# Side work of a transformer layer's routing moved between engines, and the second expert layer regrouped

## The chip, the cores and the metric

The kernel runs on one core of one Trainium2 chip. The metric is the device time of one execution in microseconds (us). Engines are named as the profile names them: PE is TensorE (PEld its weight loads), DVE is VectorE, ACT is ScalarE, POOL is GpSimd, SP is SyncE, which only issues DMAs here.

## The reference

One transformer layer on X, 4 batches of 1024 tokens with 128 features, computed as four residual steps. All parameters differ from zero and one in general.

```python
x = L0_attn_a_hidden_state                                    # (4, 1024, 128)
x = x + attn_a(layernorm(x))   # 16 heads of 8, rotary, banded: each block of 64 sees itself and the block before
x = x + ffn(layernorm(x))      # 8 experts, 2 per token
x = x + attn_b(layernorm(x))   # 8 heads of 64, full softmax over 1024 keys
x = x + ffn(layernorm(x))      # the same experts again

def attn_b(x):
    ...
    attn = softmax(einsum('bihd,bjhd->bhij', q, k) * scale)
    o = einsum('bhij,bjhd->bihd', attn, v).reshape(b, s, V_DIM)
    y = layernorm(o @ W_out + b_out, ln_gamma, ln_beta)
    return (y + x) * RSQRT2

def ffn(x):
    xn = layernorm(x) * gamma + beta
    scores, idx = top_k(softmax(xn @ Wr + br), 2)
    full = [relu(xn @ W1[e] + b1[e]) @ W2[e] + b2[e] for e in range(8)]
    c = relu(b1) @ W2 + b2
    return x + sum(scores * (full[idx] - c[idx] + c.sum(0)))
```

## The kernel before

X (`X`, 128 x 32 x 128 in f32) stays on chip as 32 token tiles of 128 tokens; a chunk is four token tiles (`TPC`), so there are eight chunks (`NCH`). The program is a row of stages with a barrier between them: banded attention, first routing and expert layer (`mixture` as stage f1m), then for the second half `full_prepare` (bp), `full_heads` (bh) and `mixture` again (f2m). Matmul operands are kept as pairs of f16 numbers, a high part and a low part, in place of one f32 number.

**full_prepare** normalises X by chunks, stores X plus its normalised form times the square root of one half, turns it for PE and splits the weights. POOL computes the inverse deviations, then waits for two small DVE operations on the gain and the bias (L2007 and the next line, behind a wait for the last constants), adds the bias `b2` to the eight chunks of X (L1948), and last splits one weight (L1953).

**full_heads** runs 32 units, one batch and head each, batch by batch. In a unit PE computes the projections of a later unit, the row maxima's scores (L2158), the scores again as keys by queries (L2174 to L2179), the product with V (L2203) and the sums (L2211); ACT does the exponentials (L2302) and the high parts (`hi`, L2286, L2293); DVE the low parts (L2377), the row maxima (L2383), and for the unit before the reciprocal of the sums (L2390) and the scaling (L2396); POOL adds up the eight exponential tiles, one copy add (L2101) and six more adds (L2104). In the last unit DVE adds them up. The order on each engine is written out by hand in the function `unit(u)` of each engine.

Beside this run the side stages of class `Late`, chunk by chunk, which take the heads' output through the output projection, its layer norm, the residual, the second layer norm and the routing. `OUT_AT[c]` names the unit in which chunk c starts. `chunks(u, k)` are those that stand k units after their start: at 0 PE's `output` and DVE's `out_stats`; at 1 POOL's `out_rstd`, DVE's `out_shift`, ACT's `normalise`, DVE's `out_add` and `stats_of`; at 2 POOL's `scales`, DVE's `shift_x`, ACT's `norm_x` and `high`; at 3 DVE's `low` (L1771), POOL's `add_normed` (L1656), PE's `turn` and ACT's `turn_out`; at 4 PE's `logits` and DVE's `take_logits`. The last two chunks (`LAST_CHUNKS`) do the same inside the expert layer, at slot tiles counted from `LAST_AT[c]`.

Tokens go to experts by groups of token tiles (`Plan`): a group with n token tiles has n+7 slot tiles of 256 rows (`GTILES`), first slot tiles are `GBASE`. DVE's `choose` (L1798 to L1815) picks each token's two experts, PE's `ranks` counts, DVE's `place` (L1831 to L1859) turns counts into slots; POOL then writes each token's normalised row to its two slots in DRAM by indirect DMA (`scatter`, L1662). `CHOOSE_AT`, `PLACE_AT` and `SCATTER_AT` say in which unit this is done, `LAST_GROUPS`, `LAST_CHOICE`, `LAST_PLACE` and `LAST_SCATTER` at which slot tile of the expert layer.

**mixture** runs over the 53 slot tiles in order. SP loads, for tile m, the weights of its expert (L1192, ring of 6) and its rows (L1203, ring of 8); the first load of a group waits for all of the group's scatters, and the first weights of a group for its placing. PE, ACT and DVE compute the two layers; ACT evicts y (L1304) and stores it. POOL's queue holds the remaining scatters with the last two chunks' POOL steps between them, then for each group 2n indirect gathers (L1272), each waiting for all of the group's stored y. Group 0 is weighed on POOL (L1241, L1245), the others on DVE (L1405), and SP writes the sets of tiles out (L1227).

Every semaphore wait stands in the queue of the engine that waits, so all that is queued behind it waits too. The scatter waits for `placed`, `norm_x` for its shift, the loads for `scattered`:

```python
        pool.wait_ge(self.placed, g + 1)              # scatter
...
                    if row == 0:                          # load
                        sp.wait_ge(scattered[g], 2 * GROUPS[g][1] * 16)
```

## Time and profile before

| | us |
|---|---|
| median of three runs | 1792.45 |
| lowest and highest | 1785.5, 1793.74 |
| the profiled execution's own time | 1787.88 |
| its span in the profile | 1786.1 |
| mean granted TensorE clock in it | 0.898 |

The profile shows one execution. Times are us from the start of the span unless ns is said. Of a timeline row the first number is the start, the second the duration, then engine, line, operation, output and inputs by the program's names, shape and type; xN says how many like instructions in a row it holds, and the bracket is the idle time of the engine before it and what ended it. A window row gives the window, its length, the busy time of PE, PE's weight loads, DVE, ACT and POOL with the number of instructions, the granted clock of TensorE as a share of full speed, the busy share of the DMA engines and GB/s. A wait row names the waiting engine, its line and what it waited for, then the total in us, how many times, and the longest.

### The profile page before, as it was taken

The numbers are of one execution on the slowest core, as the hardware profiler recorded it, in microseconds if no ns is written. First come the engines' busy times: TensorE is split into PE (matmuls) and PEld (weight loads), VectorE is DVE, ScalarE is ACT, GpSimd is POOL, SyncE is SP. The second block draws the span as 40 slices with busy tenths as digits, with TensorE's granted clock in tenths as the row PEclk, the third lists the DMA queues.
The fourth block names the chain that finished last, engine by engine and source line by source line (L and its number), as shares of the span: only waits on it lengthen the run. The fifth ranks groups of instructions, "written<-read, shape, count | busy, mean of one in ns | idle before, by whom it ended". The sixth has DMA issues, their size and how long they took to land. (4 is left out here: it accounts for less than half of the span.)

```text
span 1786.1 us, 35491 instructions
## 1 busy us (share of the span) xinstructions
PE 1379.1 (77%) x11891; PEld 758.6 (42%) x11891; DVE 1341.4 (75%) x2610; ACT 990.9 (55%) x2248; POOL 1153.2 (65%) x839
## 2 busy tenths in 40 slices
PE   4658888451999804899999898999999879388891
PEld 2346676351988702222223222322223212278891
DVE  6979999673776736677778887888787878477873
ACT  1369999450777602455555564556555545176670
POOL 5577677256770745477777676778886765363656
PEclk9889999755999956899999999999999989699996
DMA  4325000207797620101001110111011100358882
GB/s 144 87 64 191 0 0 0 85 16 226 245 319 220 196 57 12 24 21 24 21 20 23 24 24 13 27 30 27 18 30 24 24 12 13 113 170 261 270 260 84
DMA packets 102250, 152.83 MB, mean 86 GB/s; under 512 B 25064, under 2 KB 70632, under 8 KB 101608
## 3 DMA queue, kind: packets, MB, share of 16 engines
q1 hardware_dynamic: 77800, 117.92, 22.9%
q0 software_dynamic: 8192, 16.79, 3.0%
q10 hardware_dynamic: 16128, 16.46, 2.7%
q8 instruction: 73, 1.20, 0.3%
q14 instruction: 57, 0.47, 0.1%
HBM read 89.22 MB, written 35.55 MB: 70 GB/s over the span
## 5 line engine op out<-in xcount | busy, mean ns | idle before, releaser
L2104 POOL TENSOR_TENSOR bh_Es<-bh_Es,bh_E 128x1024 f32<-128x1024 f32 x186 | 461.8, 2483 | 78.3 <-ACT bh_E L2302 62.4
L2302 ACT ACTIVATE bh_E<-bh_psS 128x512 f32<-128x512 f32 x512 | 277.9, 594 | 245.6 <-PE bh_psS L2179 240.6
L2203 PE MATMUL bh_psO<-bh_E,bh_V 128*64 128x512 f32 x1024 | 279.5, 625 | 0.0
L2383 DVE TENSOR_REDUCE bh_Mx<-bh_psA 128x1 f32<-128x512 f32 x352 | 233.1, 686 | 36.5 <-PE bh_psA L2158 21.2
L2174 PE MATMUL bh_psS<-bh_QH,bh_KH 128*128 128x512 f16 x512 | 195.3, 392 | 5.5 <-ACT bh_E L2302 1.7
L2179 PE MATMUL bh_psS<-bh_QL,bh_K 128*128 128x512 f16 x512 | 193.5, 388 | 4.4 <-ACT bh_QL L2293 0.4
L460 POOL TENSOR_TENSOR a_Qx<-band_Q,band_headm 128x1024 f16<-128x1024 f16 x64 | 121.2, 1894 | 58.8 <-PE a_psS L621 58.8
L495 ACT ACTIVATE a_E<-a_psS,a_nb 128x128 f32<-128x128 f32 x512 | 148.9, 401 | 8.2 <-DVE a_nb L534 8.2
L2101 POOL TENSOR_TENSOR bh_Es<-bh_E 128x1024 f32<-128x1024 f32 x31 | 73.1, 2358 | 120.6 <-ACT bh_E L2302 120.6
L2377 DVE SCALAR_TENSOR_TENSOR bh_QL<-bh_psA,full_bkq,bh_KH 128x512 f16<-128x512 f32 x64 | 47.9, 749 | 111.3 <-ACT bh_KH L2286 103.2
L2383 DVE TENSOR_REDUCE bh_Mx<-bh_psO 128x1 f32<-128x512 f32 x160 | 109.7, 686 | 18.8 <-PE bh_psA L2158 17.8
L2174 PEld LDWEIGHTS bh_psS<-bh_QH,bh_KH 128*128 128x128 f16 x512 | 47.5, 98 | 141.6 <-issue 59.9
L2390 DVE RECIPROCAL bh_rden<-bh_psA 128x512 f32<-128x512 f32 x32 | 107.1, 3348 | 0.0
L1272 POOL DMA_INDIRECT f1m_got<-scratch_y,f_slot x64 | 68.0, 1062 | 60.1 <-DMA scratch_y<-f1m_ysb 41.2
L534 DVE TENSOR_REDUCE a_nb<-a_psS 128x4 f32<-128x512 f32 x128 | 88.1, 689 | 22.6 <-PE a_psS L621 22.6
L1356 DVE CAST f1m_Hh<-f1m_R 128x512 f16<-128x512 f32 x106 | 50.7, 479 | 69.1 <-ACT f1m_R L1297 67.2
L1297 ACT ACTIVATE f2m_R<-f2m_psZ,f2m_wbuf 128x256 f32<-128x256 f32 x212 | 83.3, 476 | 25.0 <-PE f2m_psZ L1433 16.9
L1297 ACT ACTIVATE f1m_R<-f1m_psZ,f1m_wbuf 128x256 f32<-128x256 f32 x212 | 83.5, 475 | 23.8 <-PE f1m_psZ L1433 23.8
L1662 POOL DMA_INDIRECT scratch_xs<-late_XS,late_slot x64 | 69.1, 1079 | 41.6 <-DVE late_seen L1859 24.4
L2286 ACT ACTIVATE bh_KH<-bh_psA,full_bkq 128x512 f16<-128x512 f32 x64 | 44.0, 687 | 88.6 <-PE bh_psA L2129 88.5
L1272 POOL DMA_INDIRECT f2m_got<-scratch_y,late_slot x64 | 67.6, 1056 | 35.1 <-issue 18.9
L501 ACT ACTIVATE a_Th<-a_psT 128x512 f16<-128x512 f32 x128 | 78.7, 615 | 19.5 <-PE a_psT L631 17.6
(425 smaller groups left out, 4251.0 us busy)
## 6 DMA issues: line engine op xcount, KB each, us to landing
f1m_wbuf<-scratch_wblk SPq DMA_DIRECT2D x53, 514.0 KB
f2m_wbuf<-scratch_wblk SPq DMA_DIRECT2D x53, 514.0 KB
bh_QH<-bh_KH SPq DMA_DIRECT2D x64, 128.0 KB
f1m_xs<-scratch_xs SPq DMA_DIRECT2D x53, 128.0 KB, 4.6
scratch_y<-f1m_ysb ACTq DMA_DIRECT2D x53, 128.0 KB
f2m_xs<-scratch_xs SPq DMA_DIRECT2D x53, 128.0 KB
scratch_y<-f2m_ysb ACTq DMA_DIRECT2D x53, 128.0 KB
bh_K<-bh_KH SPq DMA_DIRECT2D x32, 128.0 KB
```

Of the source, the lines that this page charges most:

```text
L460: nc.gpsimd.tensor_tensor(Qx[:, j].rearrange("p (g h) q -> p g h q", h=4), Q4[:, :, None, ds(WIN * n, WIN)].broadcast_to([P, 4, 4, WIN]), ...
L495: ins = nc.scalar.activation(E[:, j, 4 * a + p, :], psS[j][a][:, p, :], ACT.Exp, bias=nb[:, j, 4 * a + p:4 * a + p + 1])
L534: nc.vector.tensor_reduce(nb[:, j, 4 * a:4 * a + 4], psS[j][a][:], AX_X, ALU.max, negate=True).then_inc(max_done, 1)
L1272: nc.gpsimd.indirect_dma_start(out=got[:, k, t, :], out_offset=None, in_=scr[f"y{g}"][0:GTILES[g] * TS, :], in_offset=IOA(ap=slot[:, k, t: ...
L1297: ins = A.activation(R[:, h, f, :], psZ[h][a][:, i, :], ACT.Relu, bias=bias[:, s, f:f + 1], scale=1.0 / WS)
L2104: engine.tensor_tensor(Es[:], Es[:], E[:, t, :], ALU.add).then_inc(summed, 1)
L2174: nc.tensor.matmul(score_bank(u, t, a)[:], KH[:, s, t * P:(t + 1) * P], QH[:, s, a * HALF:(a + 1) * HALF], start=True, stop=False)
L2179: nc.tensor.matmul(score_bank(u, t, a)[:], K1[:, s, t * P:(t + 1) * P], QL[:, s, a * HALF:(a + 1) * HALF], start=False, stop=True).then_in ...
L2203: ins = nc.tensor.matmul(psO[s][DB * a:DB * (a + 1), :], V[:, s, t, :], E[:, t, a * HALF:(a + 1) * HALF], start=(t == 0), stop=(t == KT - 1))
L2302: nc.scalar.activation(E[:, t, a * HALF:(a + 1) * HALF], score_bank(u, t, a)[:], ACT.Exp, scale=SCALE_B).then_inc(exp_done, 1)
L2383: V_.tensor_reduce(Mx[:, i // 2, i % 2:i % 2 + 1], row_bank(u % 2, i), AX_X, ALU.max).then_inc(max_done, 1)
L2390: V_.reciprocal(rden[:], psA[:, 0]).then_inc(recip_done, 1)
```

## The change

Seven things are done. The addition of `b2` to X and the two small gain operations leave `full_prepare`: the gains are set by DVE at the start of `full_heads`, the addition becomes POOL's `add_shift` in unit `OUT_AT[c]` of each chunk, in unit 31 for the last two chunks. `out_shift` and `shift_x` become small POOL operations at the end of `out_rstd` and inside `scales`; DVE negates the means for them. `scales` has more operations, since the second normalisation is now one scale and one shift (`zscale`, `zshift`) applied to X, and X's own update another (`xscale`, `xshift`). `low` moves from four DVE operations to one POOL operation; POOL's `add_normed` is replaced by ACT's `add_x`, four operations after the last exponential of the +2 unit. The units in which chunks, choosing, placing and scattering stand are new, and so are the places of the last two chunks in the expert layer. `PLAN2` has groups of 16, 12 and 4 token tiles, with 23, 19 and 11 slot tiles, and 1, 3 and 2 sets to write out. In `mixture`, in both expert layers, SP issues the loads of a group's first tiles three tiles ahead of the group (`AHEAD`), not when a ring slot comes free.

```diff
-PLAN2 = Plan((8, 16, 8), (1, 4, 4))
+PLAN2 = Plan((16, 12, 4), (1, 3, 2))
...
+AHEAD = 3
...
+        def loads_at(m):
+            when = lambda i: max(0, i - XRING + 1, 0 if i < GTILES[0] else GBASE[group_of(i)[0]] - AHEAD)
+            return [i for i in range(N) if when(i) == m]
...
-                for m in range(XRING):
-                    load(m)
-                for m in range(N):
-                    if m >= 1 and m + WRING - 1 < N:
+                for i in loads_at(0):
+                    load(i)
+                for m in range(1, N):
+                    if m + WRING - 1 < N:
                         weights(m + WRING - 1)
-                    if m >= 1 and m + XRING - 1 < N:
-                        load(m + XRING - 1)
+                    for i in loads_at(m):
+                        load(i)
...
-                            if t == ADD_BEFORE[c]:
-                                late.add_normed(nc, pool, X, c)
+                            if t == LOW_BEFORE[c]:
+                                late.low(nc, pool, c)
...
-LAST_AT = {NCH - 2: 0, NCH - 1: 3}
-LAST_GROUPS = (2,)
-LAST_CHOICE, LAST_RANKS, LAST_PLACE = {2: (11, 12, 13)}, {2: 14}, {2: (15, 16, 17)}
-OUT_AT = {0: 9, 1: 11, 2: 17, 3: 19, 4: 25, 5: 26}
-CHOOSE_AT = {0: 15, 1: 30}
-PLACE_AT = {0: 16, 1: 31}
-SCATTER_AT = {17 + t: (t,) for t in range(8)}
-LAST_SCATTER = tuple(range(8, 32))
-RSTD_BEFORE = {NCH - 2: 9, NCH - 1: 15}
-SCALES_BEFORE = {NCH - 2: 14, NCH - 1: 18}
-ADD_BEFORE = {NCH - 2: 17, NCH - 1: 21}
+LAST_AT = {NCH - 2: 0, NCH - 1: 9}
+LAST_GROUPS = (1, 2)
+LAST_CHOICE, LAST_RANKS, LAST_PLACE = {1: (7, 7, 8), 2: (17, 18, 19)}, {1: 9, 2: 20}, {1: (10, 10, 11), 2: (21, 22, 23)}
+OUT_AT = {0: 9, 1: 11, 2: 17, 3: 18, 4: 25, 5: 27}
+CHOOSE_AT = {0: 22}
+PLACE_AT = {0: 23}
+SCATTER_AT = {24 + i: (2 * i, 2 * i + 1) for i in range(8)}
+LAST_SCATTER = tuple(range(16, 32))
+RSTD_BEFORE = {NCH - 2: 16, NCH - 1: 16}
+SCALES_BEFORE = {NCH - 2: 16, NCH - 1: 18}
+LOW_BEFORE = {NCH - 2: 16, NCH - 1: 21}
...
+    def add_shift(self, nc, pool, X, c):
+        tiles = slice(TPC * c, TPC * (c + 1))
+        nc.gpsimd.tensor_tensor(X[:, tiles, :], X[:, tiles, :], self.b2[:, None, :].broadcast_to([P, TPC, D]),
+                                ALU.add).then_inc(self.x_shifted, 1)
...
     def out_rstd(self, nc, pool, c):
...
+        pool.wait_ge(self.rstd_ready, c + 1)
+        nc.gpsimd.tensor_tensor(self.shift[:], self.neg[:], self.rstd[:], ALU.mult).then_inc(self.shift_ready, 1)
...
+        G.tensor_tensor(self.xscale[:, i], self.r1[:], self.onec[:], ALU.add)
+        G.tensor_tensor(self.xshift[:, i], self.xneg[:], self.r1[:], ALU.mult)
...
+        G.tensor_tensor(self.zscale[:, i], self.r1[:], self.r2[:], ALU.mult)
+        G.tensor_tensor(self.zshift[:, i], self.xshift[:, i], self.r2[:], ALU.mult).then_inc(self.scaled, 1)
...
+    def low(self, nc, pool, c):
+        tiles = slice(TPC * c, TPC * (c + 1))
+        pool.wait_ge(self.xs_hi, c + 1)
+        nc.gpsimd.tensor_tensor(self.XS[:, tiles, 1, :], self.z[:], self.XS[:, tiles, 0, :], ALU.subtract).then_inc(self.xs_lo, 1)
...
+    def add_x(self, nc, act, X, c):
+        act.wait_ge(self.scaled, c + 1)
+        for j in range(TPC):
+            t = TPC * c + j
+            ins = nc.scalar.activation(X[:, t, :], X[:, t, :], ACT.Identity,
+                                       bias=self.xshift[:, c % 2, j:j + 1], scale=self.xscale[:, c % 2, j:j + 1])
+        ins.then_inc(self.x_done, 1)
...
-                pool.wait_ge(b2_set, 2)
-                for c in range(NCH):
-                    tiles = slice(TPC * c, TPC * (c + 1))
-                    pool.wait_ge(added, c + 1)
-                    nc.gpsimd.tensor_tensor(X[:, tiles, :], X[:, tiles, :], b2[:, None, :].broadcast_to([P, TPC, D]),
-                                            ALU.add).then_inc(x_shifted, 1)
-                pool.wait_ge(x_shifted, NCH)
...
-                dve.wait_ge(consts_loaded, CONSTS_LOADED)
-                nc.vector.tensor_scalar(late.g2[:], gb[:], RSQRT2, None, ALU.mult).then_inc(b2_set, 1)
-                nc.vector.tensor_scalar(b2[:], bb[:], RSQRT2, None, ALU.mult).then_inc(b2_set, 1)
...
                     exp(u, 7)
+                    for c in chunks(u, 2):
+                        late.add_x(nc, act, X, c)
                     if n + 1 < U:
                         hi(n + 1, 0)
...
-                    for c in chunks(u, 1):
-                        late.out_shift(nc, dve, c)
-                    for c in chunks(u, 2):
-                        late.shift_x(nc, dve, c)
-                    for c in chunks(u, 3):
-                        late.low(nc, dve, c)
...
                 low(0, 0)
+                V_.tensor_scalar(late.g2[:], gb[:], RSQRT2, None, ALU.mult)
+                V_.tensor_scalar(late.b2[:], bb[:], RSQRT2, None, ALU.mult).then_inc(gains_set, 1)
                 low(0, 1)
...
                     for c in chunks(u, 3):
-                        late.add_normed(nc, pool, X, c)
+                        late.low(nc, pool, c)
+                    for c in chunks(u, 0):
+                        late.add_shift(nc, pool, X, c)
+                    if last:
+                        for c in LAST_CHUNKS:
+                            late.add_shift(nc, pool, X, c)
...
                 pool.wait_ge(set_up, 4)
+                pool.wait_ge(gains_set, 1)
```

## Rows read from the trace of the kernel before

**Rows 1.** The page, part 1: busy us, share of the span, instructions.

```profile
PE 1379.1 (77%) x11891; PEld 758.6 (42%) x11891; DVE 1341.4 (75%) x2610; ACT 990.9 (55%) x2248; POOL 1153.2 (65%) x839
```

**Rows 2.** Windows: length, busy us of each engine (instructions), granted clock, DMA.

```profile
754.18:937.05 182.87, 176.71 (x812) 48.53 (x808) 141.55 (x186) 106.19 (x185) 137.88 (x56) 1.00 0.10 24
937.05:1319.96 382.91, 352.87 (x1800) 106.05 (x1796) 320.04 (x496) 219.60 (x400) 294.45 (x155) 0.98 0.10 24
1319.96:1510.38 190.42, 166.10 (x828) 48.43 (x824) 154.79 (x231) 99.40 (x181) 133.09 (x69) 0.94 0.09 21
1012.45:1043.49 31.04, 24.52 (x113) 6.75 (x109) 26.89 (x40) 15.88 (x29) 20.55 (x12) 0.89 0.08 18
1342.82:1368.24 25.42, 24.38 (x150) 8.46 (x146) 19.56 (x35) 12.71 (x23) 17.17 (x7) 1.00 0.09 22
```

**Rows 3.** Timeline of DVE, then POOL, unit from 1012.45: start, duration, engine, line, operation.

```profile
1017.62 5.38 DVE L1771 SCALAR_TENSOR_TENSOR late_XS<-late_u,late_r,late_XS 128x128 f16<-128x128 f32 x4
...
1017.62 4.96 POOL L2104 TENSOR_TENSOR bh_Es<-bh_Es,bh_E 128x1024 f32<-128x1024 f32 x2
```

**Rows 4.** Waits of PE, that unit and 1097.29 to 1319.96: total, times, longest.

```profile
PE bh_psO L2158 <- DVE bh_Mx L2383: 6.2, 2, 5.8
...
PE bh_psA L2211 <- POOL bh_Es L2104: 0.9, 1, 0.9
```

**Rows 5.** Preparation's end: timelines of POOL and DVE, and a wait of DVE.

```profile
684.64 11.59 POOL L1948 TENSOR_TENSOR X<-X,bp_b 128x512 f32<-128x512 f32 x8
696.31 2.12 POOL L1953 TENSOR_TENSOR full_wkql<-bp_wkqB,full_wkqh 128x1024 f16<-128x1024 f32 x1
...
693.37 1.75 DVE L2016 TENSOR_TENSOR late_wol<-bp_woutB,late_woh 128x512 f16<-128x512 f32 x1
695.04 0.28 DVE L2020 TENSOR_TENSOR late_bob<-late_bob,bp_psC 128x128 f32<-128x128 f32 x1
...
DVE late_g L2007 <- DMA full_bb<-in_lnbB: 4.4, 1, 4.4
```

**Rows 6.** Waits of SP in the second expert layer.

```profile
SPq L1203 <- DMA scratch_xs<-late_XS,late_slot: 18.2, 1, 18.2
```

**Rows 7.** Timeline of POOL in the second expert layer.

```profile
1636.06 0.96 POOL L1662 DMA_INDIRECT scratch_xs<-late_XS,late_slot  x1 [24.35 <-DVE late_seen L1859]
...
1659.36 0.99 POOL L1272 DMA_INDIRECT f2m_got<-scratch_y,late_slot  x1 [0.30 <-issue]
...
1683.95 4.36 POOL L1241 TENSOR_TENSOR f2m_got<-f2m_got,late_gate 128x1024 f32<-128x1024 f32 x2 [4.03 <-DMA f2m_got<-scratch_y,late_slot]
1688.39 5.16 POOL L1245 TENSOR_TENSOR X<-X,f2m_got 128x1024 f32<-128x1024 f32 x2
...
1774.41 0.94 POOL L1272 DMA_INDIRECT f2m_got<-scratch_y,late_slot  x1 [0.30 <-issue]
```

**Rows 8.** Lines: one group of POOL; count, busy us, mean ns, idle before.

```profile
L1656 POOL TENSOR_TENSOR X<-X,late_u 128x512 f32<-128x512 f32 x8 | 10.2, 1277 | 0.0
```

**Rows 9.** Timeline of DVE, unit 31: first and last of 23 operations and reciprocal.

```profile
1525.46 0.27 DVE L1831 TENSOR_REDUCE late_m<-late_pr 128x16 f32<-128x128 f32 x1
...
1530.71 3.35 DVE L2390 RECIPROCAL bh_rden<-bh_psA 128x512 f32<-128x512 f32 x1
```

**Rows 10.** Timeline of POOL from unit 24 into unit 25.

```profile
1322.82 0.98 POOL L1662 DMA_INDIRECT scratch_xs<-late_XS,late_slot  x1
...
1325.10 15.62 POOL L2104 TENSOR_TENSOR bh_Es<-bh_Es,bh_E 128x1024 f32<-128x1024 f32 x6
1343.17 2.36 POOL L2101 TENSOR_TENSOR bh_Es<-bh_E 128x1024 f32<-128x1024 f32 x1 [2.45 <-ACT bh_E L2302]
```

**Rows 11.** Timeline of ACT: y copies of tiles 11 and 23, second layer.

```profile
1609.89 0.39 ACT L1304 ACTIVATE f2m_ysb<-f2m_psY 128x256 f32<-128x256 f32 x1 [0.22 <-PE f2m_psY L1451]
...
1654.12 0.38 ACT L1304 ACTIVATE f2m_ysb<-f2m_psY 128x256 f32<-128x256 f32 x1 [0.22 <-PE f2m_psY L1451]
```

**Rows 12.** The page, part 6: one DMA, KB each, us to landing.

```profile
f1m_xs<-scratch_xs SPq DMA_DIRECT2D x53, 128.0 KB, 4.6
```

More of the change, by code:

```diff
@@ L1239, in weigh_outputs @@
                     pool.wait_ge(gathered[0][0], 2 * n * 16)
+                    if late is not None:
+                        pool.wait_ge(late.x_done, (t0 + n) // TPC)
                     for k in range(2):
@@ L1394, in _ @@
                 if late is not None:
-                    dve.wait_ge(late.u_added, NCH)
+                    dve.wait_ge(late.x_done, NCH)
                 for g in range(1, NG):
@@ L1656, in add_normed @@
-        nc.gpsimd.tensor_tensor(X[:, tiles, :], X[:, tiles, :], self.u[:], ALU.add).then_inc(self.u_added, 1)
+        pool.wait_ge(self.xs_hi, c + 1)
+        nc.gpsimd.tensor_tensor(self.XS[:, tiles, 1, :], self.z[:], self.XS[:, tiles, 0, :], ALU.subtract).then_inc(self.xs_lo, 1)
     def scatter(self, nc, pool, t, k):
@@ L1728, in out_stats @@
             ins = V.bn_aggr(self.mv[:, j, :], self.stats[:, j, :])
-        ins.then_inc(self.stats_ready, 1)
-    def out_shift(self, nc, dve, c):
-        dve.wait_ge(self.rstd_ready, c + 1)
-        nc.vector.scalar_tensor_tensor(self.shift[:], self.mv[:, :, 0], -1.0, self.rstd[:], ALU.mult, ALU.mult).then_inc(self.shift_ready, 1)
+        ins.then_inc(self.aggregated, 1)
+        dve.wait_ge(self.aggregated, c + 1)
+        V.tensor_scalar(self.neg[:], self.mv[:, :, 0], -1.0, None, ALU.mult).then_inc(self.stats_ready, 1)
     def out_add(self, nc, dve, X, c):
@@ L1756, in stats_of @@
             ins = V.bn_aggr(self.xmv[:, j, :], self.xstats[:, j, :])
-        ins.then_inc(self.xstats_ready, 1)
-    def shift_x(self, nc, dve, c):
-        dve.wait_ge(self.r1_ready, c + 1)
-        if c >= 2:
-            dve.wait_ge(self.u_ready, c - 1)
-        nc.vector.scalar_tensor_tensor(self.xshift[:, c % 2], self.xmv[:, :, 0], -1.0, self.r1[:, c % 2], ALU.mult, ALU.mult).then_inc(self.xshift_ready, 1)
-    def low(self, nc, dve, c):
-        dve.wait_ge(self.xs_hi, c + 1)
-        for j in range(TPC):
-            t = TPC * c + j
-            ins = nc.vector.scalar_tensor_tensor(self.XS[:, t, 1, :], self.u[:, j, :], self.r2[:, c % 2, j:j + 1], self.XS[:, t, 0, :],
-                                                 ALU.mult, ALU.subtract)
-        ins.then_inc(self.xs_lo, 1)
+        ins.then_inc(self.xaggregated, 1)
+        dve.wait_ge(self.xaggregated, c + 1)
+        V.tensor_scalar(self.xneg[:], self.xmv[:, :, 0], -1.0, None, ALU.mult).then_inc(self.xstats_ready, 1)
     def take_logits(self, nc, dve, bank, c):
@@ L2352, in unit @@
                     exp(u, 7)
+                    for c in chunks(u, 2):
+                        late.add_x(nc, act, X, c)
                     if n + 1 < U:
@@ L2412, in unit @@
                         norm(u - 1)
-                    for c in chunks(u, 1):
-                        late.out_shift(nc, dve, c)
-                    for c in chunks(u, 2):
-                        late.shift_x(nc, dve, c)
-                    for c in chunks(u, 3):
-                        late.low(nc, dve, c)
                     if more:
@@ L2447, in _ @@
                 low(1, 0)
+                dve.wait_ge(gains_set, 1)
                 for u in range(U):
@@ L2476, in _ @@
                 G.memset(late.epsc[:], EPS)
+                G.memset(late.onec[:], 1.0)
                 pool.wait_ge(set_up, 1)
```

81 lines of the change are left out of this document (37 added, 44 removed).

## The prediction

> **What bounds the kernel now.** I read the engine totals first [rows 1]: PE works 77% of the span, VectorE (DVE) 75%, GpSimd (POOL) 65%. That average hides three stages, so next come the stretches [rows 2], cut at the starts of L2390, the reciprocal that each attention unit does once. The eight units of the first stretch hold no side work and take 182.87/8 = 22.86 us each, with PE busy for 176.71 us of 182.87 at granted clock 1.00: there PE is the bound. The 15 units to 1319.96 take 382.91 us, 40.0 more than 15 plain ones. The seven to 1510.38 take 190.42, 30.4 more, at clock 0.94. So 70 us of the stage is paid for side work. The costliest is a "+3" unit, three units after a chunk's output projection: 31.04 us, 8.2 over plain, at clock 0.89. Its engine rows name the cause [rows 3]: the four operations of `low` (L1771) hold DVE for 5.38 us from the very moment, 1017.62, at which POOL begins 4.96 us of adds. Row maxima queue behind `low`, and PE waits 5.8 us for them in one piece [rows 4]. Until 1320, POOL is hardly ever the last: the same view gives 0.9 us of PE waiting for it, in one unit of about ten.
>
> In the preparation POOL is the last engine: eight shifts of X take 11.59 us ahead of the 2.12 us weight split that ends it, while DVE's last operation is at 695.04, after a wait of 4.4 us for a bias load at L2007 [rows 5]. In the second expert layer SP stands 18.2 us for the scatters of group 1, with the weights of later tiles behind it in its queue [rows 6]; the end is a POOL chain of scatters, gathers and weighing [rows 7].
>
> **The change, part by part.** *Preparation.* The shifts and the two small gains leave it. POOL then starts its weight split at about 684.64, if its input is there, and ends 11.59 earlier. DVE loses its 4.4 us wait, which alone lets it end at 691, and by estimate up to 4 us more that POOL's two-input adds cost it (one 128x512 subtraction took 1.75 us beside them [rows 5]), so it ends near 687 too. I take **-11.5** (bounds -7.5, if DVE recovers only its wait, and -13). The gain operations move to DVE's start of the next stage, beside the first projections; POOL's wait for them ends before its first add has input: nothing.
>
> *Units 9 to 23.* `low`, `out_shift` and `shift_x` leave DVE; the shifts become tiny POOL operations, `low` one 128x512 POOL subtraction, and X's update moves from a POOL add to four ACT operations. The first scatters move from these units to later ones; two of the three groups of choosing and ranking go elsewhere. What is left over plain, per chunk: the output projection 2.56 us (a unit that holds it and little else takes 25.42 [rows 2]), four times, 10.2; in the +2 units POOL's longer `scales` and ACT's `add_x`, which stands just ahead of the next unit's `hi`, 1.5 by estimate, four times, 6.0 (bounds 0 and 2.6, two of POOL's 1.28 us adds [rows 8]); in the +3 units the PE transposes, 0.6, four times, 2.4; POOL late in units 19 and 20, which hold two chunks' work, 2.9; choosing and placing 16 tiles in units 22 and 23, where each takes about 5 us of DVE, as placing did from 1525.46 to 1530.71 [rows 9], mostly beside PE's work: 4.5 for the two (bounds 0 and 10). Sum 26.0 against 40.0: **-14**. `low` on POOL costs there what the `add_normed` did that it replaces, 1.28 us [rows 8], and nothing waits for it within the unit.
>
> *Units 24 to 30.* Here the 32 scatters of the 16-tile first group stand, four to a unit, where unit 24 had two and later ones none. Unit 24 shows POOL's chain [rows 10]: first add 2.36 (as the next unit's), two scatters 2.28 in all, six adds 15.62 back to back, then 2.45 idle until the next unit's first add. That idle time is the only slack. About half of it, by estimate, is the way back through PE's sums and the next exponentials and can't be filled. Two more scatters (+2.3) use up the other half, so POOL becomes the bound at 22.86 + 2.3 - 1.2 = about 24.0 us. On top come the side operations that can't hide on a full POOL: add_shift 1.45 (11.59/8) twice, out_rstd with its shift 1.6 twice, `scales` 3.0 twice, `low` 1.28 twice: 14.7. Seven units: 168.0 + 14.7 = 182.7 against 190.42: **-7.5** (bounds -18, if POOL runs ahead while ACT delivers, and +10, if POOL's lateness adds to PE's slower clock). What is late next is PE at its sums, L2211, which waits for POOL's last add.
>
> *Unit 31.* Placing 16 tiles stood between the last sums and the last reciprocal [rows 9]. It moves into the expert layer: **-5.2**.
>
> *Second expert layer.* Groups of 16, 12 and 4 keep 53 slot tiles. Group 0's tokens are all scattered when the stage begins; group 1 is chosen inside it, at tile 11, whose y copy came at 1609.89 [rows 11]. Group 1's 24 scatters follow at 1.46 us each (16 took 23.3 us [rows 7]), 35 us, with `scales`, `low` and the rest between them: about 1651, and group 1's first tile is number 23, whose copy came at 1654.12 [rows 11]. Two stalls: ACT's norm_x of the last chunk stands behind `scales`, which stands behind four scatters that wait for the placing, about 7 us; and the loads of group 1 come just too late, about 8 us. The old stall at tile 15, about 7 us of PE, goes. The loads now issue three tiles ahead and not seven, so SP blocks later: its 18.2 us [rows 6] would be some 9. Tile 23 comes near 1662 in the old trace's time, and group 2 is placed near 1664. Then POOL: 8 scatters 11.7, 32 gathers at 1.285 (16 took 20.56 [rows 7]) 41.1, landing 4.0, weighing twice the old 4.36 + 5.16, 19.0, and 32 more gathers 41.1, so the last one starts at 1779.6; the old one started at 1774.41. **+5** (bounds -8, with neither stall, and +17). PE isn't last: 29 tiles at the old 3.69 us from 1664 is 1771.
>
> In the first expert layer only the time of the loads changes: three tiles, 11 us by the same 3.69, are left for a 128 KB load, whose issue to landing took 4.6 us there [rows 12]. I take nothing (bounds -1 and +3).
>
> Sum: -11.5 - 14 - 7.5 - 5.2 + 5 = **-33 us**. Made against the profiled execution, 1787.88 us (span 1786.1), that is 1755. The median of the runs shown, 1792.45, stands 4.6 above it, so the changed kernel's median should be near 1760.
>
> **A rule against the change.** In the +3 unit `low` and POOL's adds ran side by side, 5.38 and 4.96 us from the same start [rows 3]. The Trainium skill, "SBUF — State Buffer", Who interferes with whom, says that a DVE instruction with two SBUF inputs contends with a GpSimd instruction that reads SBUF; these two rows agree. "Perfetto Trace Analysis" in the Trainium skill, Optimizing Scalar/DVE Operations, adds that moving work between the two might therefore not help; that is the second rival.
>
> **The rivals.** *Slower by the clock.* Full POOL units make PE stand over 3 us at L2211 in units 19, 20 and 24 to 30. Where PE stood for 5.8 us [rows 4], its clock was 0.89 and the unit 8.2 over plain [rows 2]. Nine units at 8.2 are 73.8, against 25.6 for them in my sum (22.7 and 2.9): +48, **1808**. For it: POOL's slack in unit 24 was 2.45 [rows 10]. Against: a gap in which POOL, not PE, is the bound hides the slow clock behind POOL's adds. It decides from gaps of about 3 us in most of these units. Chance 0.08.
> *Work moved, not saved.* The operations moved to POOL still hold up DVE, and through the row maxima PE, so that the units keep their 70 us; only the preparation and unit 31 gain: -11.5 - 5.2 + 5 = -12, **1780**. For it [rows 3]; against it, the row maxima and the reciprocal read one input each, and that from PSUM, so only the few two-input operations are exposed. Chance 0.22, on both sides of the 0.5% line.
> *The expert layer without stalls.* Scatters and placing are quick enough: -8 in place of +5, **1747**. Chance 0.12.
> *The boundary is worse.* Group 1's loads, three tiles ahead, leave PE and ACT idle for longer, and the double weighing holds the gathers: +17 in place of +5, **1772**. Chance 0.10.
>
> **How the numbers follow.** Forecast 1760, chance 0.48; its own range is 1748 to 1771. A measurement of this kernel can tell about 0.5%, 9 us, from no change. Faster takes the forecast, the stall-free and the bad-boundary cases, and half of the second rival: 0.81. The same: 0.11. Slower: the clock rival, 0.08. The range of 8 in 10 runs from 1742 to 1787: it takes in the bounds of the unit and expert stages, and leaves out the clock rival and the best case's tail.
>
> **What would show it.** Right: the first reciprocal of the heads comes some 11 us earlier; no unit in which L2383 holds PE for 5 us; +3 units of units 9 to 23 under 25 us; L2211 waiting for POOL in units 24 to 30, each of 24 to 27 us; the last reciprocal right behind the last sums; in the expert layer one ACT stall near tile 12 and one PE stall near tile 21 to 23, and a last gather about 5 us later after the stage's start. Wrong: units 24 to 30 at 30 us with the clock below 0.9, or DVE's two-input operations at over twice their plain durations beside POOL's new ones, or PE last in the expert layer.

## The result, and the profile after

| | before | after |
|---|---|---|
| median, us | 1789.75 (four runs) | 1761.17 (four runs) |
| lowest to highest | 1785.5 to 1793.74 | 1759.98 to 1763.86 |
| span of the profiled execution | 1786.1 | 1759.1 |

The ratio is 0.9843, with a 95% interval of 0.9813 to 0.9872: faster, by more than the 0.5% that can be told from no change. The forecast was 1760 in a range of 1742 to 1787.

The page's first lines of the changed kernel. Against [rows 1] DVE is busy for 21.4 us less, ACT for 6.6 and POOL for 9.9 us more; the four engines together for only 4 us less, and so most of the gain isn't work that went away.

```profile
span 1759.1 us, 35483 instructions
PE 1379.9 (78%) x11891; PEld 762.4 (43%) x11891; DVE 1320.0 (75%) x2562; ACT 997.5 (57%) x2256; POOL 1163.1 (66%) x880
```

The stretches of the changed kernel, again cut at the starts of the reciprocal, answer to [rows 2]: units 1 to 8, 9 to 23, 24 to 30, then unit 12 alone, unit 27 alone, and unit 31.

```profile
740.76:924.09 183.33, 176.63 (x812) 48.53 (x808) 141.65 (x185) 106.20 (x185) 137.83 (x56) 1.00 0.10 24
924.09:1290.17 366.08, 350.47 (x1820) 106.20 (x1816) 304.81 (x480) 224.46 (x408) 289.75 (x167) 1.00 0.10 23
1290.17:1475.06 184.89, 159.45 (x790) 46.63 (x792) 148.55 (x207) 97.99 (x177) 162.28 (x107) 0.95 0.11 28
998.20:1022.58 24.38, 23.61 (x116) 6.82 (x113) 22.91 (x36) 16.05 (x29) 20.13 (x13) 1.00 0.12 27
1366.00:1395.21 29.21, 26.85 (x148) 8.83 (x146) 20.25 (x35) 16.27 (x31) 24.91 (x21) 0.91 0.11 28
1475.06:1491.64 16.58, 16.53 (x72) 4.06 (x68) 14.56 (x12) 7.51 (x13) 5.83 (x6) 0.90 0.04 16
```

Units 9 to 23 take 366.08 us, not 382.91, at clock 1.00, not 0.98; unit 12, 31.04 us before, takes 24.38. Units 24 to 30 take 184.89 against 190.42. The first reciprocal comes at 740.76 against 754.18. The waits of PE in units 9 to 23, and below in units 24 to 30, answer to [rows 4]:

```profile
PE bh_psO L2154 <- DVE bh_Mx L2381: 7.0, 15, 0.7
...
PE bh_psA L2207 <- POOL bh_Es L2100: 0.2, 1, 0.2
...
PE bh_psA L2207 <- POOL bh_Es L2100: 16.5, 6, 4.2
PE bh_psA L2154 <- DVE bh_rden L2388: 3.8, 1, 3.8
PE bh_psO L2154 <- DVE bh_Mx L2381: 3.6, 8, 0.7
```

The first row of the same view of units 24 to 30 before the change:

```profile
PE bh_psO L2158 <- DVE bh_Mx L2383: 21.0, 12, 7.0
```

No row maximum holds PE for more than 0.7 us any more. In its place, in the later units, PE waits for POOL's last add, up to 4.2 us, and once, in unit 24, for DVE's reciprocal. The preparation's end on POOL, with the first operation of the next stage, answers to [rows 5]:

```profile
679.83 2.55 POOL L1951 TENSOR_TENSOR full_wkql<-bp_wkqB,full_wkqh 128x1024 f16<-128x1024 f32 x1
688.07 0.15 POOL L2474 MEMSET bh_ones<- 128x64 f32 x1 [5.69 <-POOLq L83]
```

And POOL in the second expert layer, which begins at 1500.02 (before: 1539.08), answers to [rows 7]: first scatter of group 1, first of group 2, first gather, weighing, first gather of group 1, last gather.

```profile
1577.51 1.03 POOL L1680 DMA_INDIRECT scratch_xs<-late_XS,late_slot  x1 [13.40 <-DVE late_seen L1866]
...
1631.16 0.96 POOL L1680 DMA_INDIRECT scratch_xs<-late_XS,late_slot  x1 [16.06 <-DVE late_seen L1866]
...
1642.32 0.99 POOL L1282 DMA_INDIRECT f2m_got<-scratch_y,late_slot  x1 [0.31 <-issue]
...
1688.48 7.88 POOL L1251 TENSOR_TENSOR f2m_got<-f2m_got,late_gate 128x2048 f32<-128x2048 f32 x2 [4.38 <-DMA f2m_got<-scratch_y,late_slot]
1696.44 9.46 POOL L1255 TENSOR_TENSOR X<-X,f2m_got 128x2048 f32<-128x2048 f32 x2
1706.05 1.25 POOL L1282 DMA_INDIRECT f2m_got<-scratch_y,late_slot  x1 [0.15 <-issue]
...
1748.73 0.95 POOL L1282 DMA_INDIRECT f2m_got<-scratch_y,late_slot  x1 [0.30 <-issue]
```

The layer takes 259.1 us to the end, where it took 247.0. Summed by stage, each length read from the two traces:

| stretch | before | after | difference | predicted |
|---|---|---|---|---|
| up to the first reciprocal | 754.18 | 740.76 | -13.4 | -11.5 |
| units 1 to 8 | 182.87 | 183.33 | +0.5 | 0 |
| units 9 to 23 | 382.91 | 366.08 | -16.8 | -14 |
| units 24 to 30 | 190.42 | 184.89 | -5.5 | -7.5 |
| unit 31 (to the last reciprocal) | 20.33 | 16.58 | -3.8 | -5.2 |
| last reciprocal to the expert layer | 8.37 | 8.38 | 0 | 0 |
| second expert layer to the end | 247.02 | 259.08 | +12.1 | +5 |
| span | 1786.1 | 1759.1 | -27.0 | -33 |

The expert layer was mis-sized by 7 us. The other six rows came within 3 us, and their misses nearly cancel. The sum itself missed by 6 us; that the forecast came out only 1 us off is luck, since I had set it 4.6 above the sum, for the median of the three runs shown then.

### The profile page after: what moved, and what is told of

Its sections match the earlier page's. It is cut to its first block and busy times, and to the rows that moved or that the text cites. A ratio compares the mean times of both kernels' runs of the same rounds, so it can differ in the third digit from the quotient of the medians.

```text
span 1759.1 us, 35483 instructions
## 1 busy us (share of the span) xinstructions
PE 1379.9 (78%) x11891; PEld 762.4 (43%) x11891; DVE 1320.0 (75%) x2562; ACT 997.5 (57%) x2256; POOL 1163.1 (66%) x880
## 5 line engine op out<-in xcount | busy, mean ns | idle before, releaser
L2381 DVE TENSOR_REDUCE bh_Mx<-bh_psA 128x1 f32<-128x512 f32 x352 | 233.1, 686 | 26.8 <-PE bh_psA L2154 17.9
L2388 DVE RECIPROCAL bh_rden<-bh_psA 128x512 f32<-128x512 f32 x32 | 107.2, 3350 | 12.1 <-PE bh_psA L2207 12.1
L1368 DVE CAST f2m_Hh<-f2m_R 128x512 f16<-128x512 f32 x106 | 53.3, 503 | 63.5 <-ACT f2m_R L1307 62.1
L1455 PE MATMUL f2m_psY<-f2m_wbuf,f2m_Hh 128*128 128x128 f16 x424 | 77.3, 224 | 17.5 <-DVE f2m_Hl L1370 17.5
```

What stands on the lines that cost most here:

```text
L1368: V.tensor_copy(Hh[:, h, f], R[:, h, f]).then_inc(h_hi, 1)
L2381: V_.tensor_reduce(Mx[:, i // 2, i % 2:i % 2 + 1], row_bank(u % 2, i), AX_X, ALU.max).then_inc(max_done, 1)
L2388: V_.reciprocal(rden[:], psA[:, 0]).then_inc(recip_done, 1)
```

## The experiments

The theory was that the side work's move and the preparation carry the gain, that regrouping costs time, and that in units 24 to 30 POOL is the bound. Times below are medians; the kernel before had 1785.1 to 1789.8 in the four sets of runs, so a few us between sets mean little, and ratios are to the runs of the kernel before in the same set. The stages of the profiled executions are steadier: units 9 to 23 took 365.8 to 366.1 us in all six kernels whose code there is the changed kernel's.

**The moved side work alone.** The changed kernel with the old groups and the old timetable; the shorter preparation and the loads three tiles ahead stay in it:

```diff
-PLAN2 = Plan((16, 12, 4), (1, 3, 2))
+PLAN2 = Plan((8, 16, 8), (1, 4, 4))
...
-LAST_AT = {NCH - 2: 0, NCH - 1: 9}
+LAST_AT = {NCH - 2: 0, NCH - 1: 3}
...
-SCATTER_AT = {24 + i: (2 * i, 2 * i + 1) for i in range(8)}
+SCATTER_AT = {17 + t: (t,) for t in range(8)}
...
-LOW_BEFORE = {NCH - 2: 16, NCH - 1: 21}
+LOW_BEFORE = {NCH - 2: 17, NCH - 1: 21}
```

> The changed kernel with the groups 8, 16, 8 and the whole timetable of the kernel before (units of the chunks, of choosing, placing and scattering, places of the last chunks); the side work moved off DVE, the shift of X in the units and the loads three tiles ahead stay. Theory (the moved side work is the gain, regrouping costs time in units 24 to 30 and in the expert layer): preparation and first unit -13, units 9 to 23 about -15, units 24 to 30 about -16 since no scatters stand there, unit 31 nothing, expert layer -5 to +5: about 44 us faster than before, near 1744 to 1748, so faster than the changed kernel by some 15 us. Rival (the regrouping carries a part of the gain, because scatters one tile per unit and placing in unit 31 cost as much as they did): 20 to 28 us faster than before, level with the changed kernel or behind it.

1745.54 us, ratio 0.9774 (0.9749 to 0.9799): 42.6 us faster than before, and 15.6 faster than the whole change. Its windows, units 9 to 23 and 24 to 30:

```profile
923.31:1292.53 369.22, 348.35 (x1800) 105.47 (x1796) 312.56 (x481) 222.46 (x404) 301.78 (x179) 1.00 0.10 25
1292.53:1464.17 171.64, 159.64 (x834) 47.88 (x832) 144.06 (x224) 101.23 (x184) 139.25 (x83) 1.00 0.10 23
```

Units 24 to 30 take 171.64 us, 11.6 over plain, at clock 1.00, where the changed kernel takes 184.89. Its expert layer takes 249.2 us. The theory holds; the rival doesn't.

**The regrouping alone.** The kernel before with the groups and the timetable of the changed one:

```diff
-PLAN2 = Plan((8, 16, 8), (1, 4, 4))
+PLAN2 = Plan((16, 12, 4), (1, 3, 2))
...
-OUT_AT = {0: 9, 1: 11, 2: 17, 3: 19, 4: 25, 5: 26}
+OUT_AT = {0: 9, 1: 11, 2: 17, 3: 18, 4: 25, 5: 27}
...
-SCATTER_AT = {17 + t: (t,) for t in range(8)}
+SCATTER_AT = {24 + i: (2 * i, 2 * i + 1) for i in range(8)}
-LAST_SCATTER = tuple(range(8, 32))
+LAST_SCATTER = tuple(range(16, 32))
...
```

> The kernel before with the groups 16, 12, 4 and the timetable of the changed kernel, all side work left on DVE and POOL as it was, the shift of X in the preparation, the loads as before. Theory: preparation 0, units 9 to 23 0 to -4 (no scatters there, more placing), units 24 to 30 +5 to +10 (full POOL beside low on DVE), unit 31 -4, expert layer +8 to +14: 10 to 18 us slower than before. Rival (regrouping is a gain by itself): 5 to 10 us faster.

1804.5 us, ratio 1.0094 (1.0075 to 1.0114), 16.4 us slower. With -42.6 for the other part the two add to -26.2; together they give -28.6. The total was as expected, its parts weren't. Units 9 to 23 and 24 to 30:

```profile
935.20:1334.86 399.66, 361.25 (x1820) 107.91 (x1816) 325.22 (x496) 221.68 (x404) 282.06 (x143) 0.96 0.09 21
1334.86:1520.59 185.73, 161.16 (x790) 47.03 (x792) 145.69 (x216) 96.61 (x175) 158.66 (x96) 0.94 0.11 29
```

Units 9 to 23 grew by 16.8 us (expected 0 to -4), units 24 to 30 shrank by 4.7 (expected +5 to +10), and the expert layer took 257.5. Of the 16.8 us, 10.9 lie in units 20 and 21. The reason for these stands in the rows of `low` on DVE, with POOL beside it, in units 20 and 28:

```profile
1227.07 5.37 DVE L1771 SCALAR_TENSOR_TENSOR late_XS<-late_u,late_r,late_XS 128x128 f16<-128x128 f32 x4
...
1227.07 4.95 POOL L2104 TENSOR_TENSOR bh_Es<-bh_Es,bh_E 128x1024 f32<-128x1024 f32 x2
...
1443.84 1.13 DVE L1771 SCALAR_TENSOR_TENSOR late_XS<-late_u,late_r,late_XS 128x128 f16<-128x128 f32 x4
...
1444.07 1.03 POOL L1662 DMA_INDIRECT scratch_xs<-late_XS,late_slot  x1 [0.18 <-issue]
```

In unit 20 `low` and POOL's adds begin together, 1227.07, and it takes 5.37 us. In unit 28 POOL is issuing scatters, and the same four operations take 1.13. In the kernel before it was the other way round: scatters stood in units 17 to 24, none in unit 28, and `low` took 1.13 us in its unit 20 and 5.37 in its unit 28. So scatters that stand beside `low` in place of adds shield it. That raised the question what of `low` is dear.

**low back on DVE, as one operation.**

```diff
+                    for c in chunks(u, 3):                     # DVE, ahead of the row maxima
+                        late.low_dve(nc, dve, c)
...
-                    for c in chunks(u, 3):                     # POOL
-                        late.low(nc, pool, c)
...
+        nc.vector.tensor_tensor(self.XS[:, tiles, 1, :], self.z[:], self.XS[:, tiles, 0, :], ALU.subtract).then_inc(self.xs_lo, 1)
```

> The changed kernel with low in the units back on DVE, as one 128x512 operation between the scaling and the row maxima, where it stood before; POOL has nothing in its place, the last two chunks keep it on POOL. Theory (low on DVE beside POOL's adds is what made the +3 units dear): units 12, 14, 20, 21, 28 and 30 grow by 3 to 7 us each with PE waiting over 3 us for the row maxima at a clock of 0.9, in all 20 to 40 us slower than the changed kernel. Rival (the price came from four operations and from POOL's add of the normalised X at the same moment, both gone now): under 1.5 us per unit, in all less than 9.

1767.1 us, ratio 0.9888 (0.986 to 0.9916): 5.9 us slower than the changed kernel, and 6.2 in units 9 to 23 (372.27 us). The theory falls. One 128x512 operation on DVE beside POOL's adds, in units 12 and 14:

```profile
1003.03 2.27 DVE L1680 TENSOR_TENSOR late_XS<-late_z,late_XS 128x512 f16<-128x512 f32 x1
...
1051.98 0.94 DVE L1680 TENSOR_TENSOR late_XS<-late_z,late_XS 128x512 f16<-128x512 f32 x1
```

In units 20 and 21 it took 1.48 and 0.94 us. None is near 5.38 us [rows 3].

**low on DVE as four operations.** The same with one operation for each token tile:

```diff
-        nc.vector.tensor_tensor(self.XS[:, tiles, 1, :], self.z[:], self.XS[:, tiles, 0, :], ALU.subtract).then_inc(self.xs_lo, 1)
+        for j in range(TPC):
+            t = TPC * c + j
+            ins = nc.vector.tensor_tensor(self.XS[:, t, 1, :], self.z[:, j, :], self.XS[:, t, 0, :], ALU.subtract)
+        ins.then_inc(self.xs_lo, 1)
```

> As the run with low back on DVE, but as four 128x128 operations in a row and not one of 128x512. Theory (each two-input operation of DVE that meets POOL's row of adds can lose up to one add, so it is the number of operations that made low dear before): low takes 4 to 6 us in units 12 and 20 against 0.7 to 2.3 for the single one, PE waits over 3 us there, 8 to 20 us slower than the run with one operation. Rival (it was POOL's add of the normalised X, gone in both): within 3 us of the run with one operation.

1782.31 us, ratio 0.9979 (0.9963 to 0.9996): 15.2 us slower than with one operation, on the same data. `low` on DVE and POOL beside it in unit 12, and then in unit 28, where POOL issues scatters:

```profile
1006.94 4.63 DVE L1682 TENSOR_TENSOR late_XS<-late_z,late_XS 128x128 f16<-128x128 f32 x4
...
1006.31 4.91 POOL L2109 TENSOR_TENSOR bh_Es<-bh_Es,bh_E 128x1024 f32<-128x1024 f32 x2
...
1424.96 0.90 DVE L1682 TENSOR_TENSOR late_XS<-late_z,late_XS 128x128 f16<-128x128 f32 x4
...
1424.30 1.03 POOL L1689 DMA_INDIRECT scratch_xs<-late_XS,late_slot  x1 [0.16 <-issue]
```

4.63 us against POOL's adds, 0.90 beside scatters. Units 12, 14, 20 and 21 took 29.6, 28.1, 30.3 and 28.5 us, where with one operation they took 25.7, 24.4, 26.8 and 24.7, and units 9 to 23 in all 387.26 against 372.27. So it is the number of DVE's two-input operations that meet POOL's adds which makes the step dear (how, the last section shows). Of the 21 us that four operations cost over the changed kernel in units 9 to 23, 15 go when they are merged and 6 when the one is moved to POOL.

**The scatters spread into unit 31.**

```diff
-SCATTER_AT = {24 + i: (2 * i, 2 * i + 1) for i in range(8)}
+SCATTER_AT = {24: (0, 1), **{25 + i: (2 + i,) for i in range(6)}, 31: tuple(range(8, 16))}
```

> The changed kernel with the 16 tiles' scatters spread otherwise: two tiles in unit 24, one in each of units 25 to 30, eight in unit 31, where POOL stood idle for 18 us before the next stage. Theory (POOL is the bound in units 25 to 30): these six lose 2.5 us of POOL each and about 10 to 12 us in all, the end of unit 31 moves by 0 to 2: 8 to 12 us faster than the changed kernel. Rival (the units are held by DVE and PE, POOL merely looks full): within 3 us of the changed kernel.

1752.51 us, ratio 0.9811 (0.9789 to 0.9834): 8.7 us faster than the changed kernel. Units 24 to 30 take 176.25 us, 8.6 fewer, and PE's wait for POOL there falls from 16.5 to 7.7 us:

```profile
PE bh_psA L2207 <- POOL bh_Es L2100: 7.7, 5, 2.4
```

POOL was the bound of those units, as forecast. Unit 31 is 1.3 us shorter as well, but POOL issues scatters until 1488.7, 8 us behind the last reciprocal, and the expert layer begins 3.5 us later after that reciprocal than in the changed kernel.

**The last chunk's side steps earlier.**

```diff
-LAST_AT = {NCH - 2: 0, NCH - 1: 9}
+LAST_AT = {NCH - 2: 0, NCH - 1: 5}
...
-SCALES_BEFORE = {NCH - 2: 16, NCH - 1: 18}
-LOW_BEFORE = {NCH - 2: 16, NCH - 1: 21}
+SCALES_BEFORE = {NCH - 2: 16, NCH - 1: 16}
+LOW_BEFORE = {NCH - 2: 16, NCH - 1: 16}
```

> The changed kernel with the last chunk's side steps four tiles earlier (LAST_AT of chunk 7 is 5, not 9) and its scales and low on POOL ahead of the scatters that wait for the placing, not behind some of them. Theory (the expert layer is 7 us longer than I summed because chunk 7's steps stand at tiles 11 to 13, where DVE does them with the placing and ACT waits 5.4 us for scales behind four scatters): the stall of 15 us over tiles 12 to 14 falls below 6, the 24 scatters run unbroken and 4 us earlier, the expert layer is 7 to 11 us shorter than in the changed kernel. Rival (the loads of group 1 decide, whatever stands ahead of them): the stall near tile 21 grows by what tiles 12 to 14 give back, under 3 us in all.

First the place in the changed kernel: DVE, ACT and again DVE at tiles 11 to 13 of the expert layer.

```profile
1572.24 0.68 DVE L1760 TENSOR_TENSOR late_y<-late_y,late_g 128x512 f32<-128x512 f32 x1
...
1577.07 0.15 DVE L1866 COPY late_seen<-late_end 128x1 f32<-128x1 f32 x1
...
1581.14 0.39 ACT L1314 ACTIVATE f2m_ysb<-f2m_psY 128x256 f32<-128x256 f32 x1 [5.11 <-PE f2m_psY L1457]
1586.91 1.65 ACT L1698 ACTIVATE late_z<-X,late_zshift,late_zscale 128x128 f32<-128x128 f32 x4 [5.39 <-POOL late_zshift L1668]
1588.59 0.63 ACT L1705 ACTIVATE late_XS<-late_z 128x512 f16<-128x512 f32 x1
...
1591.30 1.67 ACT L1712 ACTIVATE X<-X,late_xshift,late_xscale 128x128 f32<-128x128 f32 x4
...
1590.05 0.43 DVE L1368 CAST f2m_Hh<-f2m_R 128x512 f16<-128x512 f32 x1 [8.22 <-ACT f2m_R L1307]
```

From 1572.24 to 1577.2 DVE does the last chunk's residual and statistics and the placing, with tile 12's work behind them; ACT then waits 5.39 us for `scales`, and with ACT's own steps DVE gets nothing for 8.22 us. The y copies of tiles 11 and 14 stand 24.7 us apart, where 9.2 is the steady time of three tiles. With the edit the kernel takes 1752.34 us, ratio 0.9825 (0.9792 to 0.9857), 8.8 us faster than the changed one; its expert layer takes 248.8 us, not 259.1. ACT's wait for `scales`, a new wait of PE, and the last gather:

```profile
ACT late_z L1698 <- POOL late_zshift L1668: 2.2, 1, 2.2
...
PE f2m_bank L1604 <- DVE late_seen L1866: 6.7, 1, 6.7
...
1739.26 0.94 POOL L1282 DMA_INDIRECT f2m_got<-scratch_y,late_slot  x1 [0.30 <-issue]
```

ACT's wait fell to 2.2 us and tiles 12 to 14 have no stall any more; but PE now waits 6.7 us, once, for the placing before the last chunk's turn, and tile 10's y copy comes 12.45 us after tile 9's. The stall moved and shrank: counted from the start of the layer, tile 14 is 5.7 us earlier than in the changed kernel and tile 21 10.2. The theory holds, net of that.

**The first group weighed on DVE.**

```diff
+FIRST_WEIGHED = 43
...
-                    if g == 0:
+                    if g == 0 and late is None:
                         weigh_outputs()
...
+                    for k in range(2):
+                        for r in range(2):
...
+                            V.scalar_tensor_tensor(X[:, t, :], got[:, k, t, :], gate[:, k, t:t + 1], X[:, t, :],
+                                                   ALU.mult, ALU.add).then_inc(weighed, 1)
...
                         side(m)
+                        weigh_two(m)
```

> The changed kernel with the weighing of group 0 in the second expert layer on DVE, 32 fused operations of 128x128, four after each tile from tile 43 on; POOL goes straight on to the gathers of group 1. Theory (the 17 us of weighing stand in the POOL chain that ends last, and hold DVE up at tile 43 too): POOL's last gather comes 10 to 14 us earlier, the kernel is 8 to 12 us faster than the changed one; PE's last y copy, at 235 us of the stage, comes 8 to 13 us earlier. Rival (with the weighing gone, the gathers wait for y just as long, or DVE's 32 operations delay the tiles): under 3 us.

1747.84 us, ratio 0.9785 (0.9757 to 0.9812): 13.3 us faster than the changed kernel by medians, 9.4 by spans; the expert layer, which began 3.1 us later in this execution, took 246.5 us and not 259.1. POOL's last gather of group 0, first of group 1, last of all:

```profile
1684.49 0.94 POOL L1283 DMA_INDIRECT f2m_got<-scratch_y,late_slot  x1 [0.30 <-issue]
1696.76 1.44 POOL L1283 DMA_INDIRECT f2m_got<-scratch_y,late_slot  x1 [11.32 <-DMA scratch_y<-f2m_ysb]
...
1739.31 0.94 POOL L1283 DMA_INDIRECT f2m_got<-scratch_y,late_slot  x1 [0.30 <-issue]
```

The last gather comes 9.4 us earlier, 12.6 counted from the start of the layer. POOL has no weighing any more and now waits 11.32 us for y: the 17.3 us of weighing gave way to that wait in part, as the rival said, and the rest is the gain. PE's last y copy came at 220.5 us of the stage and not 235.5.

**The same on the side work alone.** The kernel with the old groups, 16 weighing operations on DVE from tile 38 on (the edit as above).

> The moved side work with the groups 8, 16, 8 and the old timetable, and the weighing of group 0 on DVE, 16 operations, four after each tile from tile 38 on. Theory (there POOL waits 19 us for y before group 1's gathers, so its weighing costs it nothing, but the weighing holds DVE and with it PE for 7 to 9 us at tiles 34 and 35, ahead of the y for which POOL waits): 5 to 8 us faster than that kernel, near 1739. Rival (the end is set by the gathers alone): within 2 us of it.

1740.63 us, ratio 0.9752 (0.972 to 0.9783), 4.9 us faster than without it; the expert layer takes 244.2 us, not 249.2. That is just under the 5 to 8 us expected.

**Three edits together.** The scatters, the last chunk and the weighing, in the changed kernel.

> The changed kernel with three of the edits tried one by one put together: scatters spread into unit 31, chunk 7's side steps ahead of the scatters, group 0 weighed on DVE (from tile 42 on). Theory (the three losses lie in different places of the path that sets the end: units 25 to 30, tiles 12 to 14, the POOL chain behind the gathers): the gains add, 9 + 9 + 11, the expert layer takes 235 to 240 us, the kernel about 1732 (1727 to 1738). Rival (the weighing and chunk 7's steps shorten the same chain up to the point where y is late): 1740 or more.

1734.72 us, ratio 0.972 (0.9695 to 0.9744). By spans the three edits gave -8.8, -9.5 and -9.4 one by one, 27.7 in all, and -29.1 together; by medians 8.7, 8.8 and 13.3, 30.8 in all, and 26.4 together. Within the scatter of the runs the gains add. The expert layer shows it better: the last chunk and the weighing took 10.3 and 12.6 us off it one by one, and this run 22.4. The losses lay in different places. This is the fastest version tried, 26 us faster than the changed kernel and some 50 faster than the one before. The expert layer takes 236.7 us.

**The loads as early as the ring allows, in the changed kernel and in the side work alone.**

```diff
-AHEAD = 3
+AHEAD = 7
```

> The changed kernel with the loads of a group issued as early as the ring allows (AHEAD is 7), as in the kernel before. Theory (SP would stand in the first load of group 1 from tile 16 on, with the weights of tile 22 and later behind it; but the scatters are what is late, and the weights ring holds five tiles more): the stall near tile 21 to 23 grows from 5 to some 9 to 14 us, the kernel is 3 to 9 us slower than the changed one. Rival (the order of the loads does nothing here): within 2 us.

> The moved side work with the groups 8, 16, 8 and the old timetable, the loads as early as the ring allows (AHEAD is 7). Theory (with three tiles ahead the stall of 10 us at tiles 12 and 13 of the kernel before is gone, at its tiles 5 and 8 others came): the stall at tile 13 comes back where group 1's scatters end later than tile 8, 2 to 6 us slower than that kernel with three tiles ahead. Rival: within 2 us.

1760.64 us, ratio 0.987 (0.9842 to 0.9897), against 1761.17; and 1745.03 us, ratio 0.9784 (0.9757 to 0.981), against 1745.54. Both expectations missed: on the whole kernel the edit of the loads does nothing that can be measured. SP does stand longer in the first load of group 1; the changed kernel first, the variant second:

```profile
SPq L1211 <- DMA scratch_xs<-late_XS,late_slot: 5.0, 1, 5.0
```

```profile
SPq L1211 <- DMA scratch_xs<-late_XS,late_slot: 13.3, 1, 13.3
```

But the scatters are what is late: tile 21's y copy came at 126.0 us of the stage and not 125.4, so PE lost nothing by SP's longer wait; that the weights already in the ring carried it over is likely, but no row shows it. In the first expert layer the early loads do save a little: tile 13's y copy comes 3.06 us after tile 12's in both variants, and 4.4 to 5.2 us after it in every run with three tiles ahead.

**low of the last two chunks earlier.** The side work alone with DVE's weighing, and:

```diff
-LOW_BEFORE = {NCH - 2: 17, NCH - 1: 21}
+LOW_BEFORE = {NCH - 2: 15, NCH - 1: 19}
```

> The moved side work with the groups 8, 16, 8, the old timetable and group 0 weighed on DVE, and low of the last two chunks two tiles of scatters earlier on POOL (before tiles 15 and 19, not 17 and 21). Theory (PE stands 5.1 and 3.4 us at its turn of the last two chunks for low, which waits on POOL behind scatters): 5 to 8 us faster than the run without this, near 1734. Rival (other side steps at the same tiles take the place): under 2 us.

1740.4 us, ratio 0.9745 (0.9719 to 0.9772), against 1740.63: nothing that can be measured. PE's wait for `low`, in the kernel without the edit, is gone with it; in the kernel with it, a wait at the first matmul of a tile grew from 3.7 us:

```profile
PE f2m_bank L1622 <- POOL late_XS L1692: 8.4, 2, 5.1
```

```profile
PE f2m_psZ L1455 <- issue: 9.6, 4, 5.9
```

In its profiled execution the expert layer took 241.3 us, 2.9 fewer. What PE's "issue" waits for the profile doesn't show, so where the other 5.5 us went stays open. The spans of the two executions are equal because the heads took 3.4 us longer up to their first reciprocal in this one.

## Why the prediction was right, and where it wasn't

**The bound of the units.** Right in the sum, too simple in the reason. I had `low` down as one engine's work in the way of another, and its cost as gone once it left DVE. The runs showed a finer cause: four two-input operations against a row of adds. One operation in the same place would have cost 6 us and not 21. The forecast for units 9 to 23 stood up because the change also made `low` one operation and put it on POOL; the PE waits and the clock did what the steps said (no unit of these at a clock under 1.00, the +3 units at 23.4 to 24.4 us). One part is not separated: from the regrouping alone to the changed kernel units 9 to 23 lose 33.6 us, `low` accounts for some 21 of them, and no run tells how the other 12 divide among the shifts, `add_normed` and `add_x`.

**Units 24 to 30.** The chain on POOL was the step, 24.0 us and the side operations on top; 182.7 us were summed (7.7 fewer, put down as 7.5), 184.89 measured. I put all 32 scatters here; 28 stand here, the last four in unit 31. Units 27 and 28 went to 29.2 and 28.4 us, above the 24 to 27 that I gave, with the clock at 0.91 and 0.92: the first rival's mechanism was there, in some units of seven and at a small price. PE's waits of over 3 us for POOL stand in units 26, 28 and 30 alone. Taking scatters away gave 8.6 us, which shows the bound.

**Preparation.** -13.4 to the first reciprocal against -11.5. POOL started its split at 679.83 and not at the 684.64 that I took, since DVE's wait for the bias load stood ahead of the statistics that POOL needs. The stage's end follows DVE and the barrier, not POOL any more, and the next stage's first operation comes 11.2 us earlier (688.07 against 699.29), as forecast. The other 2 us lie within the scatter of executions: from that operation to the first reciprocal the fourteen profiled ones took 52.3 to 56.1 us, the kernel before 54.9 and the changed one 52.7.

**Unit 31.** -3.8 against -5.2. The placing is gone from it, but the clock was 0.90 in it. Unit 31 was 15.3 us at clock 1.00 in the run with the scatters spread, and there the full 5 us came.

**Second expert layer: the term that was mis-sized.** I gave +5 and it was +12.1, inside its bounds of -8 and +17. The step that failed is "about 7 us" for ACT's stall: tiles 12 to 14 lost 15, because I counted only the wait for `scales` and not DVE's residual, statistics and placing at the same tiles, nor ACT's own steps behind the wait. Moving the last chunk ahead of the scatters gave 10.3 us of the layer back. The loads' stall was 5.3 us and not 8 (tile 21 stood 8.3 us after tile 20, with 3.06 steady), and the old stall, gone as forecast, had stood at tile 13 and not 15. The net of these put the placing of group 2 some 6 us later than I had it. The chain behind it was nearly right: weighing 17.3 us for 19.0, gathers 1.31 us each for group 0 and 1.38 for the others, not 1.285. PE wasn't last, as the step said, though it lost 13.6 us at tile 43 beside the weighing on POOL, which the step did not have.

**The rivals.** "Work moved, not saved" fell with the waits that answer to [rows 4]: PE waits 7.0 us in fifteen units for row maxima, the longest 0.7. Its mechanism is still there, out of the way of the row maxima: DVE's two operations of `out_add` take up to 2.17 and 2.72 us where their shortest took 0.72 and 0.69, much as before the change (up to 2.06 and 2.72). My argument that only the few two-input operations are exposed was too narrow, as the last section shows. "The expert layer without stalls" and "the boundary is worse" were about one number, and it lay between the forecast and the second of them. That the loads three tiles ahead cost nothing was forecast for the first layer; they cost 1.4 to 2.2 us there at tile 13, within the bounds given, and nothing that can be measured on the whole. A part I did not weigh: the regrouping has its own sign. With the timetable that goes with it, it costs some 16 us here, and the change would have been better without it.

**The rule.** The contention that the Trainium skill's "SBUF — State Buffer", Who interferes with whom, describes is what the four operations show: 4.63 us beside adds, 0.90 beside scatters. What "Perfetto Trace Analysis" in the Trainium skill, Optimizing Scalar/DVE Operations, says of moving work between the two engines, that it might not help, was half right: the gain of the move itself was 6 us, that of the merging 15.

## What to carry to other kernels

Beside a GpSimd engine that adds without pause, merge VectorE's small two-input operations before moving them: their number counts more than their size, and a stretch in which GpSimd only issues DMAs is a free place for them. When a change has several parts, price each against the timetable alone; here one part gave 43 us and another took 16 back. And where a step waits behind a queue, count what the waiting engine still has to do after the wait as well.

## What the runs showed of the hardware that I had not expected

The four DVE operations of 128x128 take 3.29 to 5.38 us beside POOL's adds, and 0.90 to 1.14 us beside POOL's indirect DMA issues: such an issue, 0.96 us of POOL each, doesn't hold DVE up. The first and the third of the four in unit 12 of the run with four operations, each shown alone:

```profile
1006.94 1.88 DVE L1682 TENSOR_TENSOR late_XS<-late_z,late_XS 128x128 f16<-128x128 f32 x1
...
1008.95 2.42 DVE L1682 TENSOR_TENSOR late_XS<-late_z,late_XS 128x128 f16<-128x128 f32 x1
```

The second and the fourth took 0.28 us each. The first ended just behind the add that was running, the third just behind the next one. All twelve such rows of four, in three kernels, have this pattern: the first waits out what is left of an add, the second slips in, the third waits out a whole add (2.42 or 2.43 us), the fourth slips in. So four operations wait for two adds, and one operation for what is left of one at most: 0.94 to 2.27 us for 128x512, and 0.69 beside scatters.

A DVE operation with a single input is not safe beside POOL either. The weighing on POOL (128x2048 elements) and DVE's cast of 128x512 to f16, first alone, then beside it:

```profile
1696.44 9.46 POOL L1255 TENSOR_TENSOR X<-X,f2m_got 128x2048 f32<-128x2048 f32 x2
...
1688.00 0.42 DVE L1368 CAST f2m_Hh<-f2m_R 128x512 f16<-128x512 f32 x1
...
1696.83 4.72 DVE L1368 CAST f2m_Hh<-f2m_R 128x512 f16<-128x512 f32 x1
```

0.42 us alone and 4.72 beside it. The Trainium skill, "SBUF — State Buffer", Who interferes with whom, says that casts can run in a mode that takes both of DVE's ports, and these rows agree. The row maxima, which read PSUM, kept their 0.68 to 0.69 us throughout.
